# A field-pair interaction kernel: first weight loads moved to SyncE, a new table of adds and multiplies, and another order of copies and stores

**Profiler page.** How to read it: one execution, slowest core, us unless ns; L and a number is a source line. 1 busy time by engine, 2 the same in 40 slices (tenths; PEclk the granted TensorE clock), 3 DMA queues, 4 the chain that set the end, 5 groups by cost and what they waited for, 6 DMA issues and landing times.

```text
span 572.0 us, 20979 instructions
## 1 busy us (share of the span) xinstructions
PE 555.2 (97%) x9824; PEld 180.4 (32%) x9824; DVE 526.8 (92%) x461; ACT 49.3 (9%) x55; POOL 500.9 (88%) x181
## 2 busy tenths in 40 slices
PE   7699999999998999999999999999999999999997
PEld 1123223333332333343333333333333333333322
DVE  4599999999989899999999999999999999999995
ACT  0200000200020001000110000010101001000000
POOL 2778989999989789999997999899988999899684
PEclk9799999999999999999999999999999999999999
DMA  8999487758699829788999968976967887778871
GB/s 279 399 337 228 104 203 174 206 114 181 144 246 221 172 65 221 183 208 191 358 355 301 343 139 191 221 168 155 209 130 154 221 200 174 154 188 216 186 185 38
DMA packets 41622, 116.70 MB, mean 204 GB/s; under 512 B 4544, under 2 KB 22464, under 8 KB 34880
## 3 DMA queue, kind: packets, MB, share of 16 engines
q0 software_dynamic: 7488, 54.53, 48.6%
q1 hardware_dynamic: 11472, 40.37, 19.1%
q10 hardware_dynamic: 22576, 20.46, 11.2%
HBM read 56.10 MB, written 4.72 MB: 106 GB/s over the span
## 4 chain that ended last, share of the span: by engine, by line
PE 90%; DMA 3%; DVE 3%; ACTq 2%; issue 1%; ACT 1%; SPq 0%
PE tps L448 71%; PE rps L523 17%; DVE prod L557 3%; PE tps L456 2%; DMA mult<-x_multipliers 2%; ACTq L305 1%; ACTq L375 1%; DMA xs<-x_t 1%; ACT prod L384 0%; ACT L384 0%; DVE sums L562 0%; SPq L340 0%; SPq L339 0%; SPq L305 0%
## 5 line engine op out<-in xcount | busy, mean ns | idle before, releaser
L557 DVE TENSOR_TENSOR prod<-tps,mult 128x1024 f32<-128x1024 f32 x415 | 475.8, 1217 | 33.0 <-PE tps L448 29.6
L448 PE MATMUL tps<-xs,weights 64*32 64x512 f32 x7680 | 461.5, 595 | 11.4 <-ACT prod L384 4.9
L430 POOL TENSOR_TENSOR prod<-prod 128x2048 f32<-128x2048 f32 x80 | 370.4, 4655 | 40.6 <-DVE prod L557 38.0
L448 PEld LDWEIGHTS tps<-xs,weights 64*32 64x32 f32 x7680 | 137.3, 106 | 311.9 <-DVE prod L557 154.4
L416 POOL TENSOR_TENSOR prod<-prod,mult 128x1024 f32<-128x1024 f32 x33 | 87.5, 2653 | 4.1 <-ACT prod L384 4.1
L384 ACT ACTIVATE prod<-tps 128x1024 f32<-128x1024 f32 x37 | 38.0, 1026 | 420.8 <-PE tps L448 408.5
L523 PE MATMUL rps<-prod,ones_quad 64*32 64x512 f32 x960 | 64.0, 589 | 0.0
L557 DVE TENSOR_TENSOR prod<-tps,xs 128x1024 f32<-128x1024 f32 x44 | 52.0, 1217 | 4.3 <-PE tps L448 4.2
L428 POOL DMA_DIRECT2D prod<-prod x28 | 28.3, 1010 | 10.7 <-DVE prod L557 5.4
L523 PE MATMUL rps<-prod,ones_pair 64*32 64x512 f32 x512 | 34.2, 589 | 0.0
L523 PEld LDWEIGHTS rps<-prod,ones_quad 64*32 64x32 f32 x960 | 19.4, 107 | 32.1 <-issue 31.5
(11 more groups left out here) (11 smaller groups left out, 2.5 us busy)
## 6 DMA issues: line engine op xcount, KB each, us to landing
prod<-prod POOLq DMA_DIRECT2D x52, 1024.0 KB, 9.2
mult<-x_multipliers SPq DMA_DIRECT2D x21, 1024.0 KB, 12.3
xs<-x_t SPq DMA_DIRECT2D x31, 512.0 KB, 18.1
weights<-w_t ACTq DMA_DIRECT2D x106, 128.0 KB, 6.1
sums_t<-sums ACTq DMA_DIRECT2D x17, 256.0 KB, 5.1
weights<-w_t ACTq DMA_DIRECT2D x32, 64.0 KB, 5.9
mult<-x_multipliers SPq DMA_DIRECT2D x4, 256.0 KB, 4.7
xs<-x_t SPq DMA_DIRECT2D x2, 256.0 KB, 4.2
```

Source lines behind the costliest of these rows:

```text
L430: nc.gpsimd.tensor_tensor(total, total, other, ALU.add).then_inc(added, 1)
L448: last = nc.tensor.matmul(tps[32 * q:32 * q + 32, buf, row, :], weights[E * row:E * row + E, slot, at:at + 32], x_part(row, k, c), start=T ...
L557: nc.vector.tensor_tensor(into, tps[:, i % TBUF], multiplier(m, h, c), ALU.mult).then_inc(prod_ready, 1)
```

**Timings so far.**

| what | value |
|---|---|
| median of 3 runs | 572.71 us (572.32 to 573.82) |
| the profiled execution, its own time | 574.63 us |
| its span in the trace | 572.0 us |
| TensorE matmul busy | 555.2 us, 97% |
| VectorE busy | 526.8 us, 92% |
| GpSimd busy | 500.9 us, 88% |
| ScalarE busy | 49.3 us, 9% |
| mean granted TensorE clock | 0.994 |
| DMA moved | 116.70 MB, mean 204 GB/s |
| VectorE multiplies | 459 of 496; GpSimd has 37 |

**Computes.**

```python
row, col = np.triu_indices(32, k=1)
p = x[:, row]                      # batch x pair x 64
q = x[:, col]
out = jnp.einsum('bni,oni,bno->bn', p, kernel, q)   # 2048 x 496
```

**Change tried.** SyncE now issues the weight loads of halves 0 to 7, in one order with the first fields, and the eight small copies that lay out `ones_oct`; ScalarE issued those of halves 2 to 7 and the eight copies before, ahead of its first copy out of PSUM. The table PLAN is new: GpSimd multiplies 39 chunks (37 before), DMA adds 31 halves (28 before), GpSimd adds 77 (80 before), and the first half of which GpSimd multiplies a chunk is number 2 (1 before). At the end of a group, ScalarE copies both banks and then stores both, where it copied and stored one after the other.

```diff
--- before.py
+++ after.py
@@ -118,8 +118,8 @@
 
 
 
-PLAN = ("gG.DggG.dgG.gdgg.GdGg.GD.gGgd.gGgd.DgG.Dggg.dG.ggDg.Ggdg.Ggg:dggg:ggD."
-        "gD.gGgg.dGgd.Gggg.Dggg:dGg.gdGg.Gdd.GgGd.Gggd.Ggd:gggG.dGgg:ddgg.ggg..")
+PLAN = ("gg:gggD.Dgg.gDgg.DDgg.GD.gGgd.GgdG.dGg:dgGg.gd.GggD.gGdg:ggg:ddGg.Dgd."
+        "Gg.GggD.gggD.Dggd:Dggg.Dgg.DGgg.DDg.gGgd:ggdG.ggG.dggg:dggg.Dggg.ggg..")
 DMA_ADDS = {m for m in range(NH) if PLAN[m] in "dD"}
 GPSIMD_MULTIPLIES = {m for m in range(NH) if PLAN[m] in "GD:"}
 
@@ -192,6 +192,9 @@
 def loads_in_order():
 
     out = []
+
+    for m in range(1, WBUF):
+        out.append((0, m, ("weights", m)))
     for k in range(XT):
         for b in range(2):
             if (k, b) == (0, 0):
@@ -338,12 +341,20 @@
                 if h == 0:
                     sp.dma_start(xs[:, 0, part], x[0, :, part]).then_inc(first_x_loaded[c], 16)
                 sp.dma_start(mult[:, 0, h, part], xm[0, :, h, part]).then_inc(first_mult_loaded[h][c], 16)
-            load_weights(sp, 1)
-            for what in loads_in_order():
-                if what[0] == "x":
+            for n, what in enumerate(loads_in_order()):
+                if what[0] == "weights":
+                    load_weights(sp, what[1])
+                elif what[0] == "x":
                     load_x(what[1], what[2])
                 else:
                     load_multiplier(what[1])
+                if n == WBUF:
+
+                    sp.wait_ge(ones_ready, 5)
+                    for f in range(8):
+                        rows = slice(16 * f, 16 * f + 16)
+                        at = 28 + f % 4
+                        sp.dma_start(ones_oct[rows, at:at + 1], ones_pair[rows, 30:31]).then_inc(ones_oct_ready, 16)
 
             sp.wait_ge(sums_copied[1], GROUPS_OF_SUMS)
             sp.dma_start(out[GROUPS_OF_SUMS - 1, 1], sums[:, 1, :]).then_inc(sums_stored[1], 16)
@@ -361,18 +372,11 @@
 
                         act.wait_ge(sums_stored[row], 16 * group)
                     nc.scalar.activation(sums[:, row, :], rps[:, row, :], ACT.Copy).then_inc(sums_copied[row], 1)
+                for row in range(2):
+                    if (group, row) == (GROUPS_OF_SUMS - 1, 1):
+                        continue
                     act.wait_ge(sums_copied[row], group + 1)
                     act.dma_start(out[group, row], sums[:, row, :]).then_inc(sums_stored[row], 16)
-
-
-            act.wait_ge(first_x_loaded[1], 16)
-            for m in range(2, WBUF):
-                load_weights(act, m)
-
-            act.wait_ge(ones_ready, 5)
-            for f in range(8):
-                rows = slice(16 * f, 16 * f + 16)
-                act.dma_start(ones_oct[rows, 28 + f % 4:29 + f % 4], ones_pair[rows, 30:31]).then_inc(ones_oct_ready, 16)
 
             stored = 0
             for i, (m, h, c) in enumerate(CHUNKS):
```

**Effect.** Run time went up by 1.5%.

| kernel | median, us | runs | against the kernel before, 95% interval |
|---|---|---|---|
| before | 572.64 (571.26 to 574.55) | 6 | |
| changed | 581.04 (580.07 to 588.85) | 6 | 1.0153 [1.0114, 1.0193] |

The changed kernel is slower by 8.4 us. Its profiled execution took 588.85 us, 7.8 more than its median, so sizes are also given from the trace of the kernel that had the new table alone, whose profiled execution (584.26 us) lay 0.4 us from its own median.

The account below looks back on a forecast made before the run. The prediction took TensorE and VectorE together to bound the kernel after the start, and ScalarE to limit the start. It summed 572.7 - 6.7 (start) + 1 (new table) = 567.0 us, range 562.5 to 572.5.

Parts of the forecast that it names:

- The step on the start: At the start ScalarE is the limit; removing TensorE's 4.65 us pause and most of 2.9 us at low clock saves 6 to 7.5 us.
- time saved early reaches the end: After the start TensorE and VectorE bound the kernel together, so time saved at the start should mostly reach the end.
- the allowance of 1 us for the new table: About 1 us lost to three more DMA adds and other places of waits in the new table.
- the risk, DMA adds and multiplies too close together: In the new table, TensorE waits oftener for adds and buffers; ten extra waits of about 1.1 us each give 577 us.

**Why the prediction of a faster kernel was wrong.**

A "half" is one of the 140 pieces of work, in order; the table PLAN has a letter for each. "Ahead" is ahead of the kernel before when VectorE ends a half, counted from VectorE's first multiply.

The prediction was 567.0 us (562.5 to 572.5), with 0.74 for faster; the changed kernel took 581.04, and the kernel before 572.64.

- **The step on the start was right in its mechanism and a little high in its size.** It said that ScalarE, busy with issues, copied the first chunk too late, that TensorE stood still for 4.65 us and then ran at a granted clock of 0.77, and that 6 to 7.5 us would be saved. The pause is gone, the clock is 1.00 in the same stretch, and VectorE ends half 2 6.6 us earlier and half 4 5.5 us earlier. The gain up to half 2 needs only the table's move of the first copy: with the new table and nothing else it was 7.0 us. With the old table and all the rest of the change the kernel took 567.16 us, 5.2 us less than the kernel before in the same comparison.
- **That time saved early reaches the end was right for that kernel, and not for the changed one.** With the old table the lead was 6.3 us at the end. In the changed kernel it was lost at the first stretch where data, and not an engine, set the pace.
- **The failed step is the allowance of 1 us for the new table.** The table costs 13.9 us (581.04 against 567.16 with the old one), and alone it makes the kernel before 11.4 us slower (583.85 us). The allowance was worked out from no row. The prediction named the risk, DMA adds and multiplies too close together, at 577 us, but pictured ten short waits of TensorE for adds and buffers. What came were a few long waits: in the changed kernel's trace four of VectorE for a 1 MB multiplier, 12.8 us in all and up to 5.2 us each, and waits of TensorE for reloaded fields of up to 2.9 us.
- **The main cause** is that 16 of the 71 changed entries of the table make loads late where they have little or no slack. With those 16 as before and one more half given a multiply, so that GpSimd still has 39, the kernel took 563.43 us, 17.6 us less than the changed kernel. (a) Two more DMA adds just ahead of the reload of the fields: given back to GpSimd, and nothing else changed, the lead lost there fell from 7 us to 0.5 and the kernel took 576.63 us, 4.4 us less. (b) A GpSimd multiply in half 124, the last reader of a multiplier tile: it stands behind a 4.89 us add in GpSimd's queue, so the next load went out 6.9 us after VectorE was done and took 12.2 us, for a tile wanted 14 us after that point (VectorE stood still from 528.8 to 533.8 us). With that multiply and two others moved two halves on, the 5 to 7 us that the other traces lose there were gone from its trace; the median, 578.37 us, was only 2.7 us lower. (c) Halves 106 to 111, where the load landed 13 to 16 us after its release instead of 10, for 3.5 to 7.5 us in the traces. In the kernel of 563.43 us the loss was gone; why the load is slower there stays open, and these halves were not put back alone. The medians of the single mends (4.4 and 2.7 us) add up to less than half of the 17.6 us of the whole.
- **More slack of the engines was no help.** The new table took work from both busy vector engines: VectorE has 2 multiplies fewer (GpSimd 2 more), GpSimd 3 adds fewer, and for each of those the DMA engines pay with 5.3 us of all 16. GpSimd's busy time fell from 500.9 to 494.2 us, and the time rose.
- **The trace of before had the warning.** Several of its multipliers landed just in time already: at 457.0 us for a use at 458.6, at 252.6 for 253.1, at 515.7 for 518.3, and at 550.7 for a use that VectorE reached at 549.7, its one wait of 1.0 us. The DMA share from 270 to 300 us was 1.03. A mean of 0.81 over 100 us was read in their place, and it hides both. With 2.6 us to spare at most, a delay of 7 us of any of these loads would cost over 4 us (an estimate from these times).

**What to carry to other kernels.**

Where a table decides what runs where, price each entry by what it delays, not by the engine it relieves: list for every buffer that is reloaded its last reader, the landing of the next load and the first use, and keep the slowest queue's work off the last reader where the gap is small. Moving an add from a compute engine to a DMA isn't free while loads are due; look at the DMA rows in slices of a few microseconds around the reload, never at the mean. And when a change has two parts, run each alone first: here one gave 5.2 us and the other took 11.4.

**What the runs showed of the hardware.**

- An accumulating DMA within SBUF moved 210 GB/s with the DMA engines at nine tenths, loads 392 to 418 GB/s: by these rates an add of 1 MB (5.0 us) holds them about as long as two loads of its size (2 x 2.6 us). The two mixed mostly showed 206 to 299.
- The same opening instructions did not give the same start twice. In the changed kernel TensorE waited 1.70 us for the second field and the granted clock was 1.00 from 0 to 19 us; in the kernel with halves 62 to 73 as before, whose opening is the same, it waited 3.03 us and the clock of the same stretch was 0.82, between the two levels of 1.2 and 2.4 GHz, and 4 us of lead were gone by half 2:

```profile
12.31 9.11 PE L452 MATMUL tps<-xs,weights 64*32 64x512 f32 x112 [3.03 <-DMA xs<-x_t]
```

  112 matmuls took 9.11 us there; 160 took 9.62 in the changed kernel.
- The kernel with two adds given back, in which VectorE still waits 10.2 us for multipliers, scattered from 572.11 to 581.35 us in ten runs, while the four runs of the kernel with all of the places mended, where it waits 0.9 us, lie between 562.96 and 565.19. Whether late loads are what scatters is not shown.
